# A fused attention and feed-forward kernel: up copies on ScalarE, other delays in the rehearsal, other weight buffers, and early feed-forward blocks

### Which function is being tuned?

```python
x = L0_attn_x                      # (8, 4096, 1024) float32
xn = _layernorm(x)
q, k, v = xn @ Wq.T + bq, xn @ Wk.T + bk, xn @ Wv.T + bv   # 16 heads of 64
q, k = _apply_rope(q), _apply_rope(k)
scores = einsum('bhqd,bhkd->bhqk', q, k) / sqrt(64)        # causal
s = (softmax(scores) @ v) @ Wo.T + bo
h = silu(xn @ wg.T) * (xn @ wu.T)  # wg, wu, wd: int32 / 127, hidden size 3072
g = silu(h @ wd.T)
return x + s * g
```

### Which lines change?

Five things are changed. (1) The up bank, F[1], is copied to uf by ScalarE (up_copy), the gate bank still by VectorE; job U waits for both. The rehearsal models this. (2) DDELAY goes from 7000 to 11000 ns and NDELAY from 13000 to 17000, and the rehearsal starts VectorE at 6200 ns, the fillers at 2800 ns and the fourth rope later. (3) After the last score step, the first four gate and up parts of the tail (item "g") may be put where the last fillers cannot start, in the banks of SS, which come first in the order of banks; before, one pair of parts could be put ahead of the last context run. (4) Six weight buffers of the tail lie in wqk and five in the start of lnx; four of them are filled once the last projection is done (item Z), four after the last gate block, one after its store. The first context tile goes to lnx, and its load waits for the gate blocks' products and stores, not for the last filler. (5) ScalarE does one tanh ahead of the steps.

```diff
@@ -36,8 +36,8 @@
 PACE = 0.96
-DDELAY = 7000
-NDELAY = 13000
+DDELAY = 11000
+NDELAY = 17000
@@ -127,16 +127,16 @@
         step_end, group_done, taken = {}, {}, 0
-        rope_end = {(w, 0, tt): (0 if tt < 3 else 4000) for w in "QK" for tt in range(NROPED)}
-        fill_end, fill_free, tanh_end, cev_end = {}, 0, {}, {}
-        self.items, self.scalar, self.vector = {}, [], []
+        rope_end = {(w, 0, tt): (0, 0, 1500, 6200)[tt] for w in "QK" for tt in range(NROPED)}
+        fill_end, fill_free, tanh_end, cev_end = {}, 2800, {}, {}
+        self.items, self.scalar, self.vector, self.parts = {}, [], [], 0
...
         pe = act = 0
-        dve = 4000
+        dve = 6200
@@ -144,14 +144,20 @@
         job, op = None, 0
-        copied, waiting = {}, []
+        copied, waiting, ups, up_end = {}, [], [], {}
...
             if act <= now:
-                if tanhs and copied[tanhs[0]] + to_act <= now and (ne > s or copied[tanhs[0]] + LATE <= now):
+                if ups and fill_end[ups[0]] + to_act <= now and len(waiting) - (ups[0] in waiting) == 0:
+                    m = ups.pop(0)
+                    self.scalar.append(("U", m))
+                    act = now + 480
+                    up_end[m] = now + 600
+                    fill_free = max(fill_free, act + 250)
+                elif tanhs and copied[tanhs[0]] + to_act <= now and (ne > s or copied[tanhs[0]] + LATE <= now):
@@ -200,8 +206,8 @@
                         fk, g, tt, _ = self.fill[m]
-                        dve = now + {"G": 1200, "P": 1330, "V": 1200}[fk]
-                        fill_free = dve + 250
+                        dve = now + {"G": 600, "P": 1330, "V": 1200}[fk]
+                        fill_free = max(fill_free, dve + 250)
@@ -221,7 +227,7 @@
                                 continue
-                            if w == "U" and tanh_end[a] + to_dve > now:
+                            if w == "U" and max(tanh_end[a], up_end[a]) + to_dve > now:
@@ -285,7 +291,7 @@
                     f_ok = units != 8 or cross <= now
-                elif fill_free <= now and not evicts:
+                elif fill_free <= now and not evicts and not ups:
@@ -302,13 +308,20 @@
                     pick = "s"
+                elif s + 1 == n and self.parts < 4 and exp_end.get(n - 2 + self.parts // 2, never) + to_pe <= now and \
+                        (fill_free > now or evicts or taken < n or gates):
+                    pick = "g"
...
                     now_ = now
-                if pick == "s":
+                if pick == "g":
+                    self.items.setdefault(s, []).append("g")
+                    pe = now_ + 190 + 8 * unit
+                    self.parts += 1
+                elif pick == "s":
@@ -349,9 +362,13 @@
                             self.stored.setdefault(s + 1, []).append(("X", m))
+                        if cur == ("P", NG - 1, nIT - 1, 0):
+                            self.stored.setdefault(s + 1, []).append(("Z", m))
...
                         evicts.append(m)
+                        if cur[0] == "G":
+                            ups.append(m)
@@ -451,9 +468,9 @@
         NW = 11
-        W = [wv_s[:, i * 1024:(i + 1) * 1024] for i in range(2)] + [lnx[:, i * 1024:(i + 1) * 1024] for i in range(9)]
+        W = [wqk[:, i * 1024:(i + 1) * 1024] for i in (4, 5, 0, 1, 2, 3)] + [lnx[:, i * 1024:(i + 1) * 1024] for i in range(5)]
         wo_s = tabs
-        ctile = [wqk[:, 0:4096], Vs[1]]
+        ctile = [lnx[:, 5120:9216], Vs[1]]
@@ -472,7 +489,7 @@
         F_bf = [f.bitcast(BF16) for f in F]
-        bank = F + [SS[:, i * 512:(i + 1) * 512] for i in range(4)] + C
+        bank = [SS[:, i * 512:(i + 1) * 512] for i in range(4)] + F + C
@@ -572,7 +589,9 @@
                     if t == 0:
-                        pool.wait_ge(s_fill, 2 * NFILL)
+                        pool.wait_ge(s_hb, NGATE)
+                        for i in range(2):
+                            pool.wait_ge(s_hst[i], 16 * len(range(i, NGATE, 2)))
@@ -680,15 +699,20 @@
                             load_reciprocals(k)
+                        elif what == "Z":
+                            sp.wait_ge(s_fill, 2 * k + 2)
+                            sp.wait_ge(s_conv, 16 * 6)
+                            for n in range(2, 6):
+                                load_weight(n)
...
                             sp.wait_ge(s_conv, 16 * NW)
-                            for n in range(2, 6):
+                            for n in range(6, 10):
...
                                 sp.wait_ge(s_hst[i], 16 * len(range(i, NGATE, 2)))
-                            for n in range(6, NW):
+                            for n in range(10, NW):
@@ -791,10 +815,10 @@
-                    if n < 2:
+                    if n < 4:
+                        pe.wait_ge(s_exp, NSTEP - 1 + n // 2)
+                    elif n < 6:
                         pe.wait_ge(s_fev, 2 * (NFILL - NPRE))
-                    elif n < 6:
-                        pe.wait_ge(s_exp, NSTEP)
@@ -809,16 +833,15 @@
-                def gate_group(t, r):
-                    for part in range(2):
-                        n = NB * t + 2 * r + part
-                        b = group_bank((2 * NR + 16) * t + 2 * r + part)
-                        pe.wait_ge(s_w[n % NW], 16 * (n // NW + 1))
-                        for d in range(NDC):
-                            mm = pe.matmul(b, W[n % NW][:, d * 128:(d + 1) * 128],
-                                           xnT3[:, d, t * 512:(t + 1) * 512],
-                                           start=(d == 0), stop=(d == NDC - 1), skip_group_check=True)
-                        mm.then_inc(s_wdone, 1)
+                def gate_part(t, k):
+                    n = NB * t + k
+                    b = group_bank((2 * NR + 16) * t + k)
+                    pe.wait_ge(s_w[n % NW], 16 * (n // NW + 1))
+                    for d in range(NDC):
+                        mm = pe.matmul(b, W[n % NW][:, d * 128:(d + 1) * 128],
+                                       xnT3[:, d, t * 512:(t + 1) * 512],
+                                       start=(d == 0), stop=(d == NDC - 1), skip_group_check=True)
+                    mm.then_inc(s_wdone, 1)
@@ -855,7 +878,7 @@
-                block = units = 0
+                block = parts = 0
@@ -879,18 +902,16 @@
                             next(filler)
-                            units += 1
-                            continue
-                        early = units == 16 * (NFILL - NPRE)
-                        if block == len(plan.blocks) - 1 and early:
-                            gate_group(0, 0)
-                        context_run(block)
-                        block += 1
+                        elif item == "g":
+                            gate_part(0, parts)
+                            parts += 1
+                        else:
+                            context_run(block)
+                            block += 1
...
                 for t in range(nIT):
-                    for r in range(NR):
-                        if t > 0 or r > 0 or not early:
-                            gate_group(t, r)
+                    for k in range(parts if t == 0 else 0, 2 * NR):
+                        gate_part(t, k)
@@ -964,6 +985,8 @@
                         keys_evict((q - 5) // 2)
+                act.activation(lnlg[:, 0:1], epsv, AF.Tanh)
+
@@ -973,6 +996,13 @@
+                def up_copy(n):
+                    _, hc, tt, _ = plan.fill[n]
+                    act.wait_ge(s_fill, 2 * n + 2)
+                    if plan.gate_at[hc, tt] > 0:
+                        act.wait_ge(s_hb, plan.gate_at[hc, tt])
+                    act.activation(uf, F[1], AF.Copy).then_inc(s_fev, 1)
+
@@ -983,6 +1013,8 @@
                         exponentials(k)
+                    elif what == "U":
+                        up_copy(k)
@@ -1057,6 +1089,7 @@
                     dve.wait_ge(s_ga, m + 1)
+                    dve.wait_ge(s_fev, 2 * (n - NPRE) + 2)
@@ -1086,8 +1119,7 @@
                             dve.wait_ge(s_hb, m)
-                        for f, u in zip(F, (gf, uf)):
-                            dve.tensor_copy(u, f).then_inc(s_fev, 1)
+                        dve.tensor_copy(gf, F[0]).then_inc(s_fev, 1)
```

### What did one profiled run look like?

One profiled execution on the slowest core, in us unless ns is written; L12 is line 12 of the kernel. 1 busy time (PEld: TensorE's weight loads), 2 busy tenths in 40 slices (PEclk: granted clock), 3 DMA queues, 4 the chain that ended last, 5 costly groups with the idle time before them and its releaser, 6 DMA issues.

```text
span 2192.1 us, 54738 instructions; the slowest of 8 cores (2174.3 to 2192.1 us)
## 1 busy us (share of the span) xinstructions
PE 2124.6 (97%) x20736; PEld 1020.5 (47%) x20736; DVE 1099.9 (50%) x2281; ACT 1256.1 (57%) x1442; POOL 100.7 (5%) x196
## 2 busy tenths in 40 slices
PE   4999999999999999999999999998999999999998
PEld 2644444555444455444455544433444444444443
DVE  5875575465566656566656567644123223223222
ACT  5787877878778878888877888873011010110110
POOL 0000000000000000000000000000001001000000
PEclk9999999999999999999999999999999999999999
DMA  9533133031412402212111201223876676675672
GB/s 263 139 58 67 36 61 74 25 63 45 77 41 55 81 16 62 64 33 53 48 24 33 58 24 46 63 56 119 276 250 189 210 250 184 215 249 186 213 212 91
DMA packets 137821, 236.16 MB, mean 108 GB/s; under 512 B 38752, under 2 KB 66016, under 8 KB 134752
## 3 DMA queue, kind: packets, MB, share of 16 engines
q1 hardware_dynamic: 118272, 165.04, 24.5%
q0 software_dynamic: 19296, 67.65, 13.7%
HBM read 217.16 MB, written 52.69 MB: 123 GB/s over the span
## 4 chain that ended last, share of the span: by engine, by line
PE 91%; DMA 4%; DVE 2%; issue 1%; ACT 0%; SPq 0%; DVEq 0%; ACTq 0%
PE FF L722 34%; PE CC L825 16%; PE SS L872 11%; PE FF L906 7%; PE SS L906 7%; PE SS L818 5%; PE FF L818 3%; PE CC L818 2%; PE SS L919 2%; PE CC L919 2%; PE CC L722 1%; DMA dns<-nrm 1%; DMA lnx<-wsc 1%; DMA rcu<-rec_d 1%; DMA PR<-x 1%
## 5 line engine op out<-in xcount | busy, mean ns | idle before, releaser
L973 ACT ACTIVATE PR<-SS 128x1024 bf16<-128x1024 f32 (+1 forms) x1088 | 1036.0, 997 | 238.2 <-PE SS L872 231.9
L722 PE MATMUL FF<-xnT,lnx 64*128 64x512 bf16 x4096 | 512.6, 377 | 12.7 <-DVE lnx L1090 8.1
L872 PE MATMUL SS<-QK 64*128 64x512 bf16 (+3 forms) x2304 | 380.8, 361 | 1.2 <-ACT PR L973 1.2
L722 PEld LDWEIGHTS FF<-xnT,lnx 64*128 64x128 bf16 x4096 | 208.5, 94 | 247.3 <-issue 64.1
L825 PE MATMUL CC<-PR,VT 128*32 128x512 bf16 (+3 forms) x4608 | 273.3, 361 | 0.0
L1090 DVE COPY lnx<-FF 128x512 f32<-128x512 f32 x256 | 164.8, 686 | 182.7 <-PE FF L722 182.0
L722 PE MATMUL FF<-xnT,wqk 64*128 64x512 bf16 x1824 | 230.6, 378 | 5.2 <-DVE VT L1077 2.5
L1009 ACT ACTIVATE rsc<-FF 128x512 bf16<-128x512 f32 x32 | 17.4, 594 | 379.2 <-PE FF L906 379.2
L906 PE MATMUL FF<-lnx,QK 128*128 128x512 bf16 x624 | 185.6, 379 | 3.1 <-DMA lnx<-wsc 3.1
L825 PEld LDWEIGHTS CC<-PR,VT 128*32 128x32 bf16 x4608 | 143.9, 97 | 94.4
L1211 DVE TENSOR_TENSOR PR<-SS,PR 128x512 f32<-128x512 f32 x32 | 22.0, 687 | 328.9 <-PE SS L919 328.9
(11 more groups left out here) (116 smaller groups left out, 1803.5 us busy)
## 6 DMA issues: line engine op xcount, KB each, us to landing
lnx<-wsc SPq DMA_DIRECT2D x261, 256.0 KB, 3.7
rcu<-rec_d SPq DMA_DIRECT2D x64, 256.0 KB
hid_d<-lnx SPq DMA_DIRECT2D x128, 128.0 KB, 4.5
QK<-hid_d SPq DMA_DIRECT2D x8, 2048.0 KB, 10.5
wqk<-wsc SPq DMA_DIRECT2D x59, 256.0 KB, 3.4
VT<-x POOLq DMA_DIRECT2D x22, 512.0 KB, 9.4
wsc<-wf_l POOLq DMA_DIRECT2D x40, 256.0 KB, 5.3
out<-VT POOLq DMA_DIRECT2D x40, 256.0 KB, 4.0
```

What stands on the lines that cost most here:

```text
L722: return pe.matmul(out, w[r], x[r], start=start, stop=stop, skip_group_check=True, tile_position=(64 * h, 0))
L872: mm = pe.matmul(Sl[s % 2][:, h * 512 + off:h * 512 + off + w], Ks[g % 2][64 * h:64 * h + 64, j * 128:(j + 1) * 128], q[64 * h:64 * h + 64 ...
L973: act.activation(P3[s % NP][:, :, 0:w], Sl3[s % 2][:, :, 0:w], AF.Exp, scale=0.125).then_inc(s_exp, 1)
```

### What were the times without the change?

| what | value |
|---|---|
| time before, median of 3 runs | 2189.7 us |
| span of the profiled execution, slowest core (core 7) | 2192.1 us |
| PE, ACT, DVE, POOL busy | 2124.6, 1256.1, 1099.9, 100.7 us |
| spans of the 8 cores | 2174.3 to 2192.1 us |
| ScalarE's exponentials (L973) | x1088, 1036.0 us busy |
| VectorE's copies of FF (L1090) | x256, 164.8 us busy |
| PE idle in 0 to 60 us / 60 to 400 / 400 to 1400 | 31.1 / 11.9 / 3.2 us |
| PE idle in 1400 to 1440 / 1500 to 1520 / 1540 to 1600 | 4.6 / 5.8 / 4.1 us |
| PE idle in 1600 to 2000 us | 0 us |
| longest piece of the chain of work between 400 and 1500 us | DMA dns<-nrm, 13.91 us, from 1420.84 |
| PE's waits behind 1522 us, for weights | 3.1 us (DMA lnx<-wsc) and 1.1 us (DMA wqk<-wsc) |

### Did it help?

The kernel now needs 1.0% more time.

The changed kernel took 2206.0 us, the median of 4 runs (2203.6 to 2228.8), against 2188.8 us before: 17.2 us more. The ratio is 1.0105, 95% interval 1.0066 to 1.0144. It is slower, though by less than 2%; the forecast was 2174 us.

What follows compares the result with a forecast made beforehand. TensorE was taken to bound the kernel, so only its gaps could be won: 5 + 2 + 9 - 2 = 14 us, rounded up to 16 for a clock dip, giving 2174 us, 8 in 10 between 2162 and 2190.

Steps and rivals of the forecast that it cites:

- allowances of 11 and 17 us: Late attention: longer transfer allowances in the rehearsal should spare the slowest core much of its late-transfer stalls; 9 us gained.
- The one stall that was priced: At 1420.84 us: denominator transfer took 13.91 us against an allowance of 7; some 4.6 us idle and 3 of clock.
- The end of the fillers: 1500 to 1520 us, 5.8 us idle: ScalarE's copy halves the wait, four early parts fill the rest; about 5 us gained.
- the earlier weights and context: Tail, 1540 to 1600 us: earlier weights and first context tile take perhaps 2 of the 4.1 us idle.
- ScalarE's load: Attention: 128 copies of about 0.6 us (77 us) make ScalarE some 86% busy, still below TensorE.
- late exponentials: Attention: cost counted against the gains for the copies added to ScalarE; 2 us lost.
- The rival: ScalarE's up copies queue behind exponentials, freeing FF late: 0.3 us on each of 128 blocks, 2214 us; no separate chance given.
- a clock that does not fall: Stall at 1420.84 us, granted clock 0.73: 3 us of clock loss, counted beside its idle time.

### Why was the prediction wrong?

**The main cause** of the loss (2206.0 us against 2188.8, or against 2192.6 in the next session) is the longer allowances for the transfers in the rehearsal. With them taken back and all else of the change kept, the kernel took 2192.7 us, the same as the kernel before beside it (ratio 1.0006); put alone into the old kernel, they cost 10.5 us (2202.1 against 2191.5). The step that said that allowances of 11 and 17 us would spare the slowest core 9 us of stalls failed, and with its sign. It took an allowance for slack. But every engine runs a fixed list in order, and the allowance is a place in it: a job that is put later meets other work. In every trace with the long allowances the slowest core's store of the reciprocals lies about 1420 to 1424 us, in the burst of the output weights' load, and ahead of the hidden stores in SyncE's list. In the changed kernel SyncE waited 12.10 us for 4 KB, the first hidden store took 9.10 us more, and TensorE stood 7.16 us. With the allowances taken back the store was issued after the hidden stores, and idle in 1400 to 1480 us was 0.6 instead of 5.9 us on the mean core. Long allowances alone took the old kernel from 2.9 to 6.6 us there, with the same two transfers in the chain on every core. That this one store makes the difference is read from the traces; no run moved it by itself. And its place is not all: the old kernel has it behind the hidden stores too, and its 2.9 us, which came from a late load of denominators, went down to 0.6 by some other part of the change; which part stays open. In 60 to 200 us the allowances cost as well (idle 9.3 against 4.7 us with them taken back), and in the old kernel with the long allowances more of the idle time lies elsewhere again (4.8 us in 200 to 400, against 1.9), so the size of each place depends on the rest of the lists; that part stays open too.

The 9 us were also taken from a comparison that does not bear them. The one stall that was priced came to 7.6 us (4.6 of idle time and 3 of clock), and the rest leaned on core 5, which ended 17.6 us before core 7 with a clock of 1.000. But only 3.4 of these 17.6 us are idle time of that stall (1.5 us idle on core 5 in 1400 to 1480 us, 5.0 on core 7); 5.2 us lie in 200 to 400 us (0.6 against 5.7).

**The end of the fillers** was to give 5 us, and the earlier weights and context 2 us. The first came true in size: idle between 1480 and 1520 us fell from 6.0 to 0.6 us on the mean core (on core 7 from 6.0 to 0.2). Its two means, ScalarE's copy and the early parts, were thought to add up, but the gap stays closed without either: it is 0.8 us without the early parts and 0.4 with both copies on VectorE. But in 1520 to 1600 us idle went from 5.1 to 16.9 us, where 2 us less were forecast. The early parts are not to blame, as without them the kernel took 2206.4 us. The prediction filled TensorE's gaps and did not ask what each load would then run beside. GpSimd's loads of context, bias and x, 5.5 MB, now go out ahead of the hidden chunks and most weights, by 8.3 to 21.8 us on the eight cores; before, they came 2.7 to 3.6 us behind the hidden load (on core 7 they started at 1523.4 instead of 1532.3 us). There the last group's broadcast took 13.54 us, most of it beside them, and the work behind it stood. Taking VectorE's and SyncE's lists out from behind that broadcast gained nothing (2208.1 us), since the wait turned into one for weights and hidden chunks; holding the bulk back by four parts as well gave some 10 us (2197.1). Which part of the change turned the order round is not shown: the new weight buffers and the new condition of the context load were never taken back by themselves. This loss is what eats the gain that the rest of the change has: with the short allowances TensorE is idle 5.5 us less than before in 60 to 1480 us (7.5 against 13.0 us), and 6.8 us more in 1480 to 1600 (18.0 against 11.2), the closed gap at the end of the fillers counted in.

**ScalarE's load** came out as said: about 86% busy forecast, 169.02 of 200 us measured (85%). Of the 2 us set aside for late exponentials nothing shows: with the copies back on VectorE the kernel took 2208.3 us, no less. The rival, 38 us from late up copies, did not come. What the copies do bring is a link: ScalarE now waits for VectorE's last product, so the exponentials stand still with it. With VectorE copying, the same stall reached TensorE through the unemptied FF instead (5.6 us), so the link was no cost of its own that shows.

**The clock.** Of the 9 us forecast for spared stalls 3 were for a clock that does not fall; it fell lower instead. Behind the 7.16 us wait 16 matmuls took 3.65 us against 1.90 at 2.4 GHz, and the granted clock was 0.55 from 1440 to 1450 us and 0.66 from 1520 to 1540 us.

**The range** of 2162 to 2190 us was too narrow on the upper side, as it allowed only for gains that stay away, not for transfers that change places.

### What carries over to other kernels?

In a schedule that is rehearsed and then fixed, a longer allowance is no slack but a new order: after such a change, look at what each transfer that an engine waits for now runs beside. Where a sequencer must wait for a small transfer to land before it issues the next, everything behind it in its list waits as long as a bulk load in flight stretches that transfer; urgent issues are better ahead of it. When the end of a stage is rearranged, list the loads whose release hangs on it, since they may pass the ones that are needed first; here a wait that counts 12 finished parts instead of 8 was worth some 10 us.

### What did the runs show of the hardware?

The time of a small transfer depends on its company. The 4 KB store of reciprocals took 3.11 us at 1518 us and 12.10 us beside the output weights' load; the 2 MB of hidden chunks took 12.5 to 17.4 us in the kernel before, issued ahead of the 5.5 MB of bulk, 13.6 to 19.3 us with the bulk held back and 24.6 to 35.4 us when issued 1 to 3 us behind it, although SyncE and GpSimd issued on queues of their own. The Trainium skill, page "DMA: Bandwidth & Descriptors", section "Issuing engines are not separate DMA queues", states that transfers started by any engine "will ultimately run on the same 16 DMA engines and interleave with each other". By that rule the later load has to share with the earlier one, and the traces agree: the 16 engines' share was 1.01 in 1540 to 1560 us. The same page, section "Two DMAs through the same engine are not ordered", says that a transfer which reads what another wrote must wait for its completion before it is issued; that is the wait in SyncE's list which the burst stretched.
